# Edge geometry stored in 49 pieces, base loads issued first, weights and the short tile moved: four graph layers on one core

## What was changed

The geometry is stored in 49 pieces by the sync queue, each four groups behind the store of gathered rows. The first two base loads and the short tile's load come first on the scalar queue. The preparation of weights becomes a part of the first piece that VectorE does in a sort's turn. The short tile has buffers of its own and is done in the waits of the flags, the merge and its carries. Scoring begins beside base tile 15, not 14. VectorE no longer waits for all base stores before the softmax (sync and GpSimd do, as before, and now for the short tile's as well).

```diff
-BASE_USES = [len(range(t, BT + 1, 2)) for t in range(2)]
+BASE_USES = [len(range(t, BT, 2)) for t in range(2)]
...
-SCORE_AT, TILE_SCORES = 14, 2
+SCORE_AT, TILE_SCORES = 15, 2
...
-        *base_f, bof, bmf, brf, short_x = carve(kept_g[:, :, :].rearrange("p c k -> p (c k)"),
-                                                (2 * BJ * F,) * 3 + (2 * BJ * 2 * F, 24 * BJ, 8 * BJ, BL * F))
+        *base_f, bof, bmf, brf, scf, sqf, sof, smf, srf = carve(kept_g[:, :, :].rearrange("p c k -> p (c k)"),
+                                                (2 * BJ * F,) * 3 + (2 * BJ * 2 * F, 24 * BJ, 8 * BJ, BL * F, BL * F, 2 * BL * F, 12 * BL, 4 * BL))
+        short_x, short_q = (t[0:BR // BL, :].rearrange("p (j f) -> p j f", f=F) for t in (scf, sqf))
+        short_o = sof[0:BR // BL, :].rearrange("p (q j f) -> p q j f", q=2, f=F)
+        short_s, short_r = (t[0:BR // BL, :].rearrange("p (t j) -> p t j", j=BL) for t in (smf, srf))
...
+            def dump_geo(g, s, k):
+
+                if isinstance(g, int) and g == 0:
+                    sp.wait_ge(S("geo_made"), 1)
+                here = bass.ds(g * GC, GC)
+                sp.dma_start(ex[:, here, 2 * F:EW], geo_o[:, here, :]).then_inc(S("geo_out"), 16)
+
+            steps(sp, [(dump, 0), (dump_geo, 4)], n=OC // GC)
...
+            sp.wait_ge(S("short_out"), 32)
...
-            pool.wait_ge(S("geo_out"), 16)
+            pool.wait_ge(S("geo_out"), 16 * (OC // GC))
...
-            act.wait_ge(S("squares"), 1)
-            act.activation(len1[:, :, 0], len1[:, :, 1], ACT.Sqrt).then_inc(S("lengths"), 1)
-            act.wait_ge(S("geo_made"), 1)
-            act.dma_start(edge_x.rearrange("(p c) k -> p c k", c=OC)[:, :, 2 * F:EW], geo_o[:, :, :]).then_inc(S("geo_out"), 16)
-            def root(out_t, in_t, done):
-
-                act.activation(out_t, in_t, ACT.Sqrt).then_inc(done, 1)
-
+            x_base, s_base, o_base = (t[0:BT * P * BJ, :].rearrange("(t p j) f -> t p (j f)", p=P, j=BJ) for t in (x, states, out))
 
             def base_in(g, s, k):
                 need(act, S("base_used"), g - 1)
                 act.dma_start(bx[:, s % 2, :, :].rearrange("p j f -> p (j f)"),
                               x_base[bass.ds(g, 1), :, :].rearrange("a p j -> p (a j)")).then_inc(S(f"base_in{s % 2}"), 16)
+
+            for t in range(2):
+                base_in(t, t, 0)
+            act.dma_start(short_x, x[BT * P * BJ:, :].rearrange("(p j) f -> p j f", j=BL)).then_inc(S("short_in"), 16)
+            act.wait_ge(S("squares"), 1)
+            act.activation(len1[:, :, 0], len1[:, :, 1], ACT.Sqrt).then_inc(S("lengths"), 1)
...
-            act.wait_ge(S("weights_made"), 1)
-            for t in range(2):
-                base_in(t, t, 0)
-            act.dma_start(short_x[0:BR // BL, :], x[BT * P * BJ:, :].rearrange("(p j) f -> p (j f)", j=BL)).then_inc(S("short_in"), 16)
...
                     act.dma_start(t[:, a, :, :], keys_d[a, P + by:P + by + SORT].rearrange("(b c l) -> c b l", b=2, l=P))\
                        .then_inc(S("shifted_in"), 16)
+            act.wait_ge(S("short_made"), 1)
+            root(short_r[:, 0:3, :], short_s[:, 8:11, :], S("short_roots"))
...
             act.wait_ge(S("turn_ps"), len(turns()) + 1)
             act.copy(sort_a, psum[0][:, :]).then_inc(S("sort_turned"), 1)
+            act.wait_ge(S("short_made"), 2)
+            root(short_r[:, 3, :], short_s[:, 11, :], S("short_roots"))
...
             last.then_inc(S("sort_turned"), 1)
+            act.wait_ge(S("short_made"), 3)
+            for q, t in enumerate((states, out)):
+                act.dma_start(t[BT * P * BJ:N, :].rearrange("(p j) f -> p j f", j=BL), short_o[:, q, :, :]).then_inc(S("short_out"), 16)
...
-            act.wait_ge(S("base_var"), BT + 1)
-            root(brad[0:BR // BL, BT % 2, 0:3, 0:BL], bsum[0:BR // BL, BT % 2, 8:11, 0:BL], S("base_rad"))
-            act.wait_ge(S("base_var4"), BT + 1)
-            root(brad[0:BR // BL, BT % 2, 3, 0:BL], bsum[0:BR // BL, BT % 2, 11, 0:BL], S("base_rad4"))
-            act.wait_ge(S("base_rows"), BT + 1)
-            for q, t in enumerate((states, out)):
-                act.dma_start(t[BT * P * BJ:N, :].rearrange("(p j) f -> p (j f)", j=BL),
-                              bout[0:BR // BL, BT % 2, q, 0:BL, :].rearrange("p j f -> p (j f)")).then_inc(S(f"base_out{BT % 2}"), 16)
...
-            dve.wait_ge(S("weights_in"), 16 * WEIGHT_LOADS)
-            link(v.tensor_tensor(wsc[:, :, :], wl0[:, :, :], fcr[:, :].unsqueeze(1).to_broadcast([2 * F, HEADS, F]), ALU.mult))
-            link(v.memset(wsr[0:2 * F, HEADS:HEADS + F], 0.0))
-            link(v.tensor_reduce(wsr[0:2 * F, 0:HEADS], wsc[:, :, :], AX, ALU.add))
...
-            dve.sem_inc(S("weights_made"), 1)
...
+            def weights():
+
+                dve.wait_ge(S("weights_in"), 16 * WEIGHT_LOADS)
+                link(v.tensor_tensor(wsc[:, :, :], wl0[:, :, :], fcr[:, :].unsqueeze(1).to_broadcast([2 * F, HEADS, F]), ALU.mult))
+                link(v.memset(wsr[0:2 * F, HEADS:HEADS + F], 0.0))
+                link(v.tensor_reduce(wsr[0:2 * F, 0:HEADS], wsc[:, :, :], AX, ALU.add))
...
+                dve.sem_inc(S("weights_made"), 1)
...
+            def parts(stage, many):
+                for _ in range(many):
+                    chain = next(stage, None)
+                    if chain is not None:
+                        chain.settle()
+
+            def short_tile():
+
+                chain = whole
+                sm, by = (lambda i: short_s[:, i, :]), (lambda i: short_r[:, i, :].unsqueeze(2).to_broadcast(list(short_x.shape)))
+                dve.wait_ge(S("short_in"), 16)
+                yield chain(v.tensor_tensor(short_x, short_x, bias0_all[0:BR // BL, :].unsqueeze(1).to_broadcast(list(short_x.shape)), ALU.add))
+                yield from centre(short_x, short_x, short_q, sm, chain)
+                yield from spread_out(sm, chain)
+                dve.sem_inc(S("short_made"), 1)
+                yield Ready(dve, S("short_roots"), 1)
+                v.tensor_tensor(short_o[:, 0, :, :], short_x, by(2), ALU.mult)
+                yield chain(v.tensor_tensor(short_x, short_x, by(1), ALU.mult))
+                yield chain(v.tensor_tensor(short_x, short_x, b3_cent[0:BR // BL, :].unsqueeze(1).to_broadcast(list(short_x.shape)), ALU.add))
+                yield from squares(short_x, short_q, sm, chain)
+                yield from inverse(sm, chain, S("short_made"))
+                yield Ready(dve, S("short_roots"), 2)
+                v.tensor_tensor(short_o[:, 1, :, :], short_x, by(3), ALU.mult).then_inc(S("short_made"), 1)
...
+                weights()
+                one = two = iter(())
...
+            short = short_tile()
+            parts(short, 14)
+            next(short)
             dve.wait_ge(S("shifted_in"), 64)
...
                     dve.sem_inc(S("sort_part"), 1)
+                    dve.wait_ge(S("short_roots"), 1)
+                    parts(short, 1)
                     dve.wait_ge(S("sort_turned"), turned + 1)
...
+            parts(short, 4)
+            next(short)
             dve.wait_ge(S("tails_turned"), 1)
...
             dve.sem_inc(S("tails_made"), 1)
+            dve.wait_ge(S("short_roots"), 2)
+            parts(short, 1)
             dve.wait_ge(S("tails_turned"), 2)
...
-            b, pp = BT % 2, BR // BL
-            cz, oz = bc[0:pp, b, 0:BL, :], bout[0:pp, b, :, 0:BL, :]
-            sm = lambda i: bsum[0:pp, b, i, 0:BL]
-            dve.wait_ge(S("short_in"), 16)
-            dve.wait_ge(S("base_rows"), BT)
-            link(v.tensor_tensor(cz, short_x[0:pp, :].rearrange("p (j f) -> p j f", f=F), bias0_all[0:pp, :].unsqueeze(1).to_broadcast([pp, BL, F]), ALU.add))
-            weave(centre(cz, cz, bsq[0:pp, b, 0:BL, :], sm, whole))
-            weave(spread_out(sm, whole))
...
-            for s in range(2):
-                dve.wait_ge(S(f"base_out{s}"), 32 * BASE_USES[s])
```

More of the change, by code:

```diff
@@ L467, in dump @@
                 sp.dma_start(ex[:, bass.ds(g * GC, GC), 0:2 * F], row[:, s, :, 0:2 * F]).then_inc(rows_kept.sem(s), 16)
-            steps(sp, [(dump, 0)], n=OC // GC)
+            def dump_geo(g, s, k):
[4 more added lines that the diff above has]
+            steps(sp, [(dump, 0), (dump_geo, 4)], n=OC // GC)
             def flags(tag, table_row, used, down=False):
@@ L666, in _ @@
                 pool.wait_ge(S(f"base_out{b}"), 32 * BASE_USES[b])
+            pool.wait_ge(S("short_out"), 32)
             results_out("l0")
@@ L965, in base_in, with root @@
                               x_base[bass.ds(g, 1), :, :].rearrange("a p j -> p (a j)")).then_inc(S(f"base_in{s % 2}"), 16)
+            for t in range(2):
[3 more added lines that the diff above has]
+            act.activation(len1[:, :, 0], len1[:, :, 1], ACT.Sqrt).then_inc(S("lengths"), 1)
+            def root(out_t, in_t, done):
+                act.activation(out_t, in_t, ACT.Sqrt).then_inc(done, 1)
             def base_radii(g, s, k):
```

(40 more changed lines are left out.)

## The computation

```python
x = _layernorm(x + gnn0(x))   # heads of attention over edges: project source and target rows, softmax per source, weighted sum
x = _layernorm(x + gnn1(x))   # per edge: small MLP of edge_weight, spherical harmonics of edge_attr_3, coupling, scatter by dst
x = _layernorm(x + gnn2(x))   # 4-head attention over edges: softmax per receiver, weighted sum, @ Wout
x = _layernorm(x + gnn3(x))   # per edge: row of src times 16 harmonics of edge_attr_3, scatter by dst, @ W + b
# x: (100000, 32) f32; 25000 edges (src random, dst sorted); geometry = harmonics and rotations of the edge vectors
# a node without edges gets only the layernorms and the biases
```

## The kernel as it stood

| what | before |
|---|---|
| median of 3 runs | 3018.91 us (3013.86 to 3024.08) |
| the profiled execution | 3022.82 us, span 3021.0 us |
| busy: VectorE, GpSimd, TensorE, ScalarE | 2137.4, 2093.0, 1682.7, 520.6 us |
| 0 to 100 us: VectorE, GpSimd busy | 52.86, 75.53 us |
| 300 to 400 us: VectorE, GpSimd busy | 90.27, 75.33 us |
| 500 to 600 us: VectorE, GpSimd busy | 90.28, 54.77 us |

### Profiler output for the unedited kernel

How to read it: one execution, slowest core, us unless ns; L and a number is a source line. 1 busy time by engine, 2 the same in 40 slices (tenths; PEclk the granted TensorE clock), 3 DMA queues, 4 the chain that set the end, 5 groups by cost and what they waited for, 6 DMA issues and landing times.

```text
span 3021.0 us, 34963 instructions
## 1 busy us (share of the span) xinstructions
PE 1682.7 (56%) x7207; PEld 1305.8 (43%) x7207; DVE 2137.4 (71%) x4286; ACT 520.6 (17%) x1857; POOL 2093.0 (69%) x2109
## 2 busy tenths in 40 slices
PE   0001101144427887888888885554598576666663
PEld 0000000144414555666666663443355375566663
DVE  6499988998886887999999995555643364545442
ACT  0001100233312221122222211000343201111111
POOL 7777777477765774776666634776577777777776
PEclk9999995555555665555555555555665587777776
DMA  8812221477732443111111111222122200000000
GB/s 61 76 38 64 43 57 24 113 159 154 148 74 54 94 91 73 23 27 26 26 26 26 25 22 30 38 39 37 27 46 46 47 15 14 15 15 15 16 16 10
DMA packets 408368, 147.24 MB, mean 49 GB/s; under 512 B 326006, under 2 KB 382217, under 8 KB 408296
## 3 DMA queue, kind: packets, MB, share of 16 engines
q1 hardware_dynamic: 301024, 63.98, 11.0%
q0 software_dynamic: 62720, 39.11, 8.8%
q10 hardware_dynamic: 44552, 43.40, 6.9%
HBM read 67.42 MB, written 66.20 MB: 44 GB/s over the span
## 4 chain that ended last, share of the span: by engine, by line
DVE 36%; issue 27%; POOL 22%; DMA 4%; PE 4%; ACT 2%; another core or an unknown queue 2%; DVEq 1%; POOLq 1%; ACTq 0%; SPq 0%
POOL row L609 14%; POOL out L623 7%; DVE late L1810 5%; DVE early L1447 4%; DVE msg L1820 3%; DVE early L1448 3%; DMA row<-states,win 2%; DVE early L1873 2%; DVE late L1793 2%; DVE early L1711 1%; DVE msg L1817 1%; PE bank L795 1%; DMA row<-edge_x,win 1%; DVE late L1800 1%
## 5 line engine op out<-in xcount | busy, mean ns | idle before, releaser
L609 POOL DMA_INDIRECT row<-states,win x784 | 780.2, 995 | 318.8 <-issue 218.1
L641 POOL DMA_INDIRECT row<-in_x,win x392 | 392.5, 1001 | 126.1 <-issue 114.3
L937 PE MATMUL bank<-late,zs 128*128 128x128 f32 x1568 | 278.3, 360 | 214.6 <-DVE msg L1883 188.3
L937 PEld LDWEIGHTS bank<-late,zs 128*128 128x128 f32 x1568 | 270.5, 273 | 226.2 <-issue 226.2
L1711 DVE TENSOR_TENSOR_SCAN early<-flag,early,bank 32x512 f32<-32x512 f32 x192 | 241.2, 1256 | 150.7 <-DMA flag<-cont_d 66.8
L623 POOL DMA_INDIRECT out<-early,win_p x196 | 260.6, 1330 | 73.9 <-issue 57.7
L1873 DVE TENSOR_TENSOR early<-row,kept_g 128x2048 f32<-128x2048 f32 x49 | 112.6, 2298 | 270.2 <-DMA row<-states,win 270.2
L727 PE MATMUL bank<-ident,early 128*128 128x128 f32 x116 | 38.5, 445 | 433.4 <-DVEq L1461 375.4
L609 POOL DMA_INDIRECT row<-edge_x,win x196 | 208.6, 1064 | 91.1 <-issue 51.5
L623 POOL DMA_INDIRECT out<-row,win_p x196 | 205.1, 1047 | 89.8 <-issue 57.2
L609 POOL DMA_INDIRECT row<-res_g,win x196 | 209.1, 1067 | 66.3 <-issue 54.0
(11 more groups left out here) (370 smaller groups left out, 3719.5 us busy)
## 6 DMA issues: line engine op xcount, KB each, us to landing
flag<-cont_d SPq DMA_DIRECT2D x196, 64.0 KB
states<-early SPq DMA_DIRECT2D x49, 256.0 KB, 2.5
row<-states,win POOLq DMA_INDIRECT x784
kept_g<-in_x ACTq DMA_DIRECT2D x39, 320.0 KB, 3.8
states<-kept_g ACTq DMA_DIRECT2D x39, 320.0 KB
out<-kept_g ACTq DMA_DIRECT2D x39, 320.0 KB
kept<-row SPq DMA_DIRECT2D x147, 64.0 KB
row<-in_x,win POOLq DMA_INDIRECT x392
```

The costliest lines, as they stand in the source:

```text
L609: pool.indirect_dma_start(dest, None, tab, bass.IndirectOffsetOnAxis(win[:, turn, j, slot, c:c + 1], 0))\
L641: pool.indirect_dma_start(row[:, s, c, j * F:(j + 1) * F], None, x, bass.IndirectOffsetOnAxis(win[:, turn, j, s, c:c + 1], 0))\
L937: last = pe.matmul(psum[1 + s % 2][:, 0:P].rearrange("p (c e) -> p c e", c=GC), w3_d[:, q, :], v3[:, q, :, :], start=(q == 0), stop=(q == 15))
```

## Timing with the edit

Faster: a run takes 0.76% less time than it did.

The changed kernel took 2999.06 us (2992.59 to 3003.34), the one before in the same comparison 3021.78 us (3013.86 to 3027.99): ratio 0.9924, 95% interval 0.9911 to 0.9937, 22.7 us faster. Measured again in a second comparison, the same two kernels took 2982.74 and 3028.27 us: ratio 0.9864, interval 0.9839 to 0.9890, 45.5 us faster. Where not said otherwise, "after" is the first profile, whose execution took 2999.93 us with a span of 2997.9 us.

What follows compares the result with a forecast made beforehand. Up to the softmax GpSimd's gathers were taken to cap VectorE's 55 us gain: layer 0's last window 832.72 - 28 + 7 = 812, scores end 828, softmax 829 instead of 871; 3018.9 - 42 = 2977 us, range 2960 to 2997.

Steps and rivals of the forecast that it cites:

- VectorE's wait of 45.7 us goes: Before the first base tile: VectorE no longer stands still 45.7 us for a load queued behind the geometry store.
- GpSimd's 28 us behind TensorE go: During layer 0's gathers: the 28.1 us GpSimd loses to buffers TensorE has not read should go.
- Layer 0 begins 7 us later (4 by slower gathers, 3 by the last pieces): Charge to GpSimd: 4 us for slowed gathers and the start sharing queues, 3 us for the last geometry pieces.
- The softmax follows the last scores by 1 us: At the first softmax: scoring ends at 828 us and the softmax can follow at 829, where 871 was.
- What follows moves with the softmax: After the first softmax: everything that follows hangs on it and moves with it, 42 us.
- The end moves alike: At the kernel's end: the same 42 us come off, 3018.9 - 42 = 2977 us.
- The rival named in the prediction: Between row stores: 49 geometry pieces delay buffer release 1.5 us a group, 70 us in all, leaving 3045; slower 0.02.

## Review

### Why the prediction was wrong

The forecast was 2977 us, 42 us faster, with a range of 2960 to 2997; it came to 2999.06, 22.7 us faster. The direction was right, the size in the compared runs was half of the forecast.

The measured outcome has two main causes. The first: the 49 pieces of geometry take away VectorE's wait of 45.7 us behind one large store on the scalar queue, and with it a wait of GpSimd for buffers that TensorE has not read (28.1 us, then 1.5). Put alone into the kernel before, the pieces gave a ratio of 0.9929 (0.9906 to 0.9952), about 22 us. The second is the shorter way from the last scores to the softmax, called the tail here, 24.0 us before and 8.2 after: 6.3 of it by the short tile (14.5 us of tail with it put back), 8 by scoring from tile 15 (16.2 us of tail with 14 in the changed kernel, and layer 1 7.6 us later), the remaining 1.6 perhaps by the last wait for base stores that VectorE no longer has (2.74 us before), which no run took apart.

In the first pair of profiles the softmax came 26.1 us earlier: 10.3 us since the last scores began earlier, which is put down to the pieces (836.71 us, and 857.78 in the changed kernel with the single store back), and 15.8 us by the tail. The 22 us and the 15.8 are not to be added up to the 22.7 us measured. The 22 us come from a later comparison, in which the single store held VectorE for 58.5 us in the profile of the kernel before, and the pieces brought the last scores forward by 25.7 us, with the tail as it was. Where the store blocks longer, the pieces have more to gain.

Issuing the base loads first is no cause of the vanished wait: with that alone VectorE still waited 43.9 us. That kernel was faster than before all the same, ratio 0.9953 (0.9936 to 0.9971). VectorE went on 0.8 us after the blocked issue ended, where it had been 8 to 9 us with the loads behind the store; beside the pieces there is no such wait left to shorten.

Step by step:

- *VectorE's wait of 45.7 us goes.* Right. The prediction laid the wait to a load behind the geometry store on the scalar queue and did not say which part of the change ends it. It is the pieces, and not the new place of the first loads: with loads first and one store, the third load's issue took 47.31 us and VectorE waited 43.9; with the pieces alone and the loads at their old place, it did not wait. The Trainium skill says in "DMA: Bandwidth & Descriptors", section "Queues, rings and completion order", that the scalar engine's DMAs share one row of rings, which each DMA engine works off in ring order. The 47.31 us that the third load's issue took behind the store agree with it.
- *GpSimd's 28 us behind TensorE go.* Right: 1.5 us are left, and layer 0's gathers took 277.5 us instead of 302.6, 25.1 less.
- *Layer 0 begins 7 us later (4 by slower gathers, 3 by the last pieces).* This term of the sum was mis-sized: it began 16.1 us later. The last pieces made the wait for stores 10.8 us instead of 4.0, and 11.5 to 14.4 in every other profile with pieces, against 4.0 to 5.3 with one store: the pieces trail by four groups, so that five of them are issued only after the last row store, in 3.40 us, and must land before GpSimd may go on. That wait grew by 6.8 us, where 3 were charged. The gathers of x ended 9.8 us later, where 4 were charged. Less the time that they waited for row stores (0 to 9.0 us), they ended at 526.8 to 534.2 us in the six profiles in which VectorE stands still for 37 to 60 us, 530.8 on average, and at 535.0 to 541.2, 537.8 on average, in the five in which it does not. One of the six has the pieces, and a wait of 37.1 us put on VectorE by extra copies of ScalarE (532.5), so it is not the pieces: a VectorE that is not idle costs GpSimd some 7 us.
- *The softmax follows the last scores by 1 us.* The second miss, of 5 us: it starts 6.3 us after they end. ScalarE still has base stages behind the last scores, until 842.0 us, and VectorE ends the last base tile with them, at 842.9. VectorE's lead did not help there; it was spent waiting, 53.0 us for ScalarE instead of 28.0.
- *What follows moves with the softmax.* Right: the softmax came 26.1 us earlier, layer 1 25.6 us.
- *The end moves alike.* Up to layer 3. The last stage took 622.8 us after and 618.8 before in the first pair of profiles, and 606.8 and 608.5 in the second; it is not a part of the change.

The two misses are 9 us at layer 0's begin and 5 at the softmax; 3 us more went since the gathers saved 25.1 us and not 28, and some 1 us was won between the last window and the last scores. That makes the 16 us between the softmax forecast for 829 and that at 844.9; the other 3 us are the last stage, 4.0 us longer, and the spread of the runs.

The forecast took one profile's 45.7 us for the wait. In a second profile of the unaltered kernel it was 58.5 us, GpSimd's loss 39.0 us, and layer 1 began at 1203.0 instead of 1186.9 us. In the second comparison the gain was 45.5 us, ratio 0.9864. The second profiles of the two kernels have their softmaxes 41.1 us apart, where the first pair has 26.1, and in them the changed kernel's last stage is 1.7 us shorter instead of 4.0 longer. In these profiles the size of the gain goes with how long the one store happens to block; with two profiles of each kernel, the second ones from different chips, that is likely and not shown. The 42 us lie between the two measurements, but that the second comparison's 2982.74 us fall near the forecast is luck: the two mis-sized terms are there as well (layer 0 began at 551.2 us, the softmax came 6.4 us after the scores ended). What makes the store take longer in one profile than in another was not tried. The rival named in the prediction, pieces that hold up the release of gather buffers by 1.5 us a group, 70 us in all, rested on no measured row (and 2977 + 70 is 3047, not the 3045 given). It did not happen: in the changed kernel GpSimd had no wait for row stores between its first and its last gather of x; in the profiles with the single store it had 1.2 to 9.0 us.

### What to carry to other kernels

Behind a large store of short runs the next DMA of the same queue was held up here for 47 to 73 us, and with it everything that its engine had to do after that, computing included; moving the first loads ahead of the store made the next load wait. Look at what follows such a store on its engine, and try it in pieces on a queue whose engine has nothing else to do. Mind the last pieces where a hand-over waits for them: here, where the pieces lagged by four groups, GpSimd waited 12.6 us on average at that one place instead of 4.7 (another lag was not tried). When an engine off the critical chain gains a lead, look for what the other chain waits for last, and shorten that too: starting to score one tile later gained nothing by itself (ratio 0.9999) and brought layer 1 forward by 7.6 us once VectorE was ahead.

### What the runs showed of the hardware

- The issue of a 320 KB load on the scalar queue took 0.36 us in the changed kernel and 47.31 us behind a store of 25088 runs of 152 bytes (in the kernel before with the first loads moved ahead); ScalarE's next activation shows 46.99 us of idle time before it that is put down to the issue alone. A copy that ScalarE had to do between the store and that load still ran, at 66.50 us.
- That store made VectorE wait for 45.7 us in one profile of the kernel before and 58.5 us in another. The DMA engines showed a share of 1.05 in the first 100 us of both; with pieces it was 0.25 to 0.28, though as many bytes go out in all. The Trainium skill puts the least transfer for full rate at 512 bytes ("DMA: Bandwidth & Descriptors", section "Specifications"); the runs here are of 152 bytes in both forms, so no run shows what longer ones would give; what the pieces change is when they go and on which queue, and which of the two matters was not tried.
- While VectorE stood still, from 64 to 105 us of the kernel before, every gather of GpSimd took 0.94 to 0.97 us; beside a working VectorE single ones took up to 1.32 us in the same stretch after the change. All 392 gathers of x together kept GpSimd busy for 389.0 to 395.2 us in the six profiles in which VectorE stood still for a time, and 396.0 to 400.1 us in the five others. The Trainium skill has a mechanism in "SBUF — State Buffer", section "SBUF: two separate sides": while VectorE is in a two-port mode, GpSimd cannot write descriptors. The longer gathers beside a working VectorE agree with it; over all 392 the difference in their end is some 7 us (530.8 against 537.8 us on average, the waits for row stores taken off). That it is this mechanism no run here shows.
